# Longer scan lines in a four-layer convolution kernel: x1, gates and x2 as one DMA each, and a depthwise convolution without pad columns

## The chip, the cores and the metric

One core of a Trainium2 chip. The metric is the device time of one execution in microseconds (us). The kernel before ran three times: 9723.03, 9721.81 and 9717.28 us, median 9721.81.

## The reference, cut to what matters

x has 16 images of 32 channels and 256 x 256 pixels, float32. Four layers follow each other, each adding its result to x. The change is in layers 1 and 2:

```python
# layer 1: four gated scans over the group-normalised x, then a 1x1 convolution and a ReLU
out[0] = x[0]; out[i] = relu(w[i-1] * out[i-1] + x[i])     # left, right, up, down; w = sigmoid(weights), the same for all b and c
x = x + relu(einsum('bkhw,ck->bchw', concat([lc, rc, uc, dc]), conv_w) + conv_b)
# layer 2: a 3x3 depthwise convolution (zero padding) of the group-normalised x,
# its weights from a small MLP on the channel means of each image
x = x + conv(gn(x), kernels[b, c, 3, 3])
```

## The kernel before

The program runs stages one after the other: setup, spectrum, mixing, inverse (layer 0), the vertical scans, then for each of four groups of 4 images the function `scan_depthwise_phase` (the horizontal scans of this group, and, from the second group on, the depthwise convolution of the group before it), a last depthwise stage, and the gate and attention layer. Only `scan_depthwise_phase` and the small `kernels_phase` are touched.

**Tiling.** An image's 256 rows are four quarters of 64 rows, a quarter is cut into 8 chunks of 8 rows. A step is one chunk index of one image, in all quarters: 128 partitions x 2048 float32, or 1 MB. A phase has 32 steps, ordered so that the 4 images share one chunk (`chunk(n) = n // 4`), and so one set of gates. Before, a partition is (row pair j, channel), with the four quarters side by side in it, 512 elements each. So a load is four DMAs, one for each row pair j, of 32 partitions with four runs of 2 KB (`rows`, L883).

**Queues of one step n.** SP issues all loads in one order (L932 to L940): `load_x(n+2)` (waits until x2 of step n-2 is stored and `count(n-2)` is over), at every fourth step `load_gates` for the next chunk (two directions, 1 MB each), `load_rows(n+1)`, the convolution's input `tile` (waits for `conved`: the convolution n has read the single tile buffer), and `load_pb(n+1)`, the vertical scans' result (waits for the forward mix of step n). POOL issues the stores of x2 (`store_x2`) and of the convolution's output (`store_x3`). ACT runs `rectify(n-1)`, `normalise(n+1)`, `unload(n)` (which reads the convolution out of PSUM and sums it), `count(n-1)` (two passes that sum x2 and its square). VectorE (DVE) runs four scans of 128 x 2048 a step, two for each direction, with `add(n-1)`, which adds the layer's result to x, between the directions.

**TensorE's order** (L1153 to L1160) is `backward(n-1)`, the first two of the nine taps (`EARLY`), `turn(n-1)`, which transposes the rectified result for `add(n-1)`, the other seven taps, and `forward(n)`. A tap is 16 matmuls of 32x32 tiles over two rows of 256. `add(n-1)` waits for `turn(n-1)`, and so for the early taps and for `tile`. The tile's rows have a pitch of 264 floats, with one column of the image's mean on both sides. The mean stands for the zero padding since the convolution reads the unnormalised x; `shift` takes it off again.

Of the kernel before, what the change touches and what calls it, by code (L numbers as in the profile page):

```python
# [12 lines left out]
P = 128  # L13
C = 32
# [831 lines left out]
EARLY = 2  # L846


def scan_depthwise_phase(nc, top, tag, b0, x1, pb, gates, io, norm, x2, mv2, dw):
# [6 lines left out]
    with Phase(nc) as mem:  # L856
        sb = lambda n, s: mem.enter_context(nc.sbuf_tensor(tag + n, s, F32))
        gt = sb("gate", [P, 2, 2, Q, 512])
        x_in, xn = sb("x_in", [P, 4, Q, 512]), sb("xn", [P, 2, CE])
        pb_in = sb("pb_in", [P, Q * Q, 2 * QR])  # L860
# [22 lines left out]
        rows = lambda v, at, b, k, j: bass.AP(v.tensor, at + b * (C * HW) + (k * RC + 2 * j) * W, [[HW, C], [QR * W, Q], [1, 512]])  # L883
        with nc.Block() as block:
            @block.sync
            def _(sp):
                def load_gates(k):
                    if k >= 2:
                        sp.wait_ge(step, 8 * GI * (k - 1))
                    for d in range(2):  # L890
                        for j in range(Q):
                            sp.dma_start(gt[C * j:C * j + C, k % 2, d, :, :],
                                         bass.AP(gates.tensor, d * HW + (k * RC + 2 * j) * W, [[0, C], [QR * W, Q], [1, 512]])
                                         ).then_inc(gate_full[k % 2], 16)

                def load_x(n):
                    if n >= 4:
                        sp.wait_ge(x2_out[n % 4], 64 * (n // 4))
# [44 lines left out]
            def _(pool):  # L943
                def store_x2(n):
                    pool.wait_ge(added, n + 1)
                    for j in range(Q):
                        pool.dma_start(rows(x2, W, image(n), chunk(n), j), x_in[C * j:C * j + C, n % 4, :, :]).then_inc(x2_out[n % 4], 16)  # L947

                def store_x3(n):
                    pool.wait_ge(evac, n + 1)  # L950
                    for j in range(Q):
                        pool.dma_start(rows(dw["x3"], 0, dw["b0"] + n // ND, n % ND, j), out[C * j:C * j + C, n % 2, :, :]).then_inc(o_out[n % 2], 16)
# [7 lines left out]
                for s in range(4):  # L960
                    pool.wait_ge(x2_out[s], 64 * (STEPS // 4))
# [5 lines left out]
            def _(act):  # L967
                def normalise(n):
                    b = image(n)
                    act.wait_ge(x_full[n % 4], 64 * (n // 4 + 1))  # L970
                    if n >= 2:
                        act.wait_ge(step, 8 * (n - 1))
                    act.activation(xn[:, n % 2, :], flat(x_in[:, n % 4, :, :]), ACT.Identity,
# [8 lines left out]
                def count(n):  # L982
# [4 lines left out]
                    act.activation(seen[:, :], flat(x_in[:, n % 4, :, :]), ACT.Identity, bias=neg[:, i:i + 1],  # L987
                                   accum_out=sums[:, i, 0, k:k + 1]).then_inc(summed, 1)
                    act.wait_ge(summed, n + 1)
                    act.activation(seen[:, :], flat(x_in[:, n % 4, :, :]), ACT.Square, bias=neg[:, i:i + 1],  # L990
# [29 lines left out]
            @block.vector  # L1020
            def _(dve):
# [3 lines left out]
                def scans(n, d):  # L1025
                    at = 8 * n + 4 * d
                    g, xs = flat(gt[:, chunk(n) % 2, d, :, :]), xn[:, n % 2, :]
# [10 lines left out]
                def add(n):  # L1038
                    dve.wait_ge(back, n + 1)
                    xs = flat(x_in[:, n % 4, :, :])  # L1040
                    dve.tensor_tensor(xs, xs, flat(ps[:, :, :]), ALU.add).then_inc(added, 1)  # L1041

                def prepare(n):
# [7 lines left out]
                    if k == 0:  # L1051
                        dve.tensor_tensor(diag[:, :, :], eye[:, :].unsqueeze(1).to_broadcast([P, TAPS, C]),
                                          dw["kern"][:, e, :].unsqueeze(2).to_broadcast([P, TAPS, C]), ALU.mult)
                        dve.tensor_copy(tile[:, :, COL - 1:COL + W + 1:W + 1], m.unsqueeze(2).to_broadcast([P, RD + 2, 2]))
                        dve.tensor_copy(tile[0:C, 0, COL:COL + W], m[0:C, :].to_broadcast([C, W])).then_inc(prepared, 1)
                    else:
                        dve.tensor_copy(tile[P - C:P, RD + 1, COL:COL + W], m[P - C:P, :].to_broadcast([C, W])).then_inc(prepared, 1)
# [6 lines left out]
                for n in range(STEPS):  # L1064
                    if n % GI == 0:
                        k = chunk(n)
                        dve.wait_ge(gate_full[k % 2], 128 * (k // 2 + 1))
# [28 lines left out]
            def _(pe):  # L1096
# [10 lines left out]
                def forward(n, start):  # L1107
# [3 lines left out]
                    for g in range(Q):  # L1111
                        for j in range(Q):
                            nc.tensor.matmul(ps[C * g:C * g + C, j, :].rearrange("p (r q l) -> p r q l", q=Q, l=QR), eye[C * j:C * j + C, :],
                                             pb_in[C * j:C * j + C, Q * g:Q * g + Q, :].rearrange("p q (r l) -> p r q l", l=QR),
# [18 lines left out]
                def taps(n, t0, t1, start):  # L1133
# [5 lines left out]
                    for tap in range(t0, t1):  # L1139
                        dy, dx = tap // 3, tap % 3  # L1140
                        for j in range(Q):
                            for q in range(Q):
                                row = 2 * j + dy
                                last = nc.tensor.matmul(ps_d[C * j:C * j + C, q, :].rearrange("p (r w) -> p r w", w=W), diag[C * q:C * q + C, tap, :],  # L1144
                                                        tile[C * q:C * q + C, row:row + 2, COL - 1 + dx:COL - 1 + dx + W],
                                                        start=(tap == 0), stop=(tap == TAPS - 1), tile_position=(C * q, C * j))
# [3 lines left out]
                if dw is not None:  # L1150
                    taps(0, 0, TAPS, True)
# [13 lines left out]
def kernels_phase(nc, top, tag, NB, mv, norm, io, kern, shift, shift_near):  # L1165


    with Phase(nc) as mem:
# [7 lines left out]
        with nc.Block() as block:  # L1176
# [6 lines left out]
            def _(dve):  # L1183
# [12 lines left out]
                ch.then(dve.tensor_reduce(total[:, :], kern, AX.X, ALU.add))  # L1196
                ch.then(dve.scalar_tensor_tensor(shift, total[:, :], -1.0, norm[:, :, 2], ALU.mult, ALU.mult))
# [550 lines left out]
def program(nc, NB, io, y):  # L1748
# [9 lines left out]
    with ExitStack() as top:  # L1758
# [25 lines left out]
        with ExitStack() as dyn:  # L1784
            kern = dyn.enter_context(nc.sbuf_tensor("kern", [P, NB, TAPS], F32))
            shift, shift_near = (dyn.enter_context(nc.sbuf_tensor(n, [P, NB], F32)) for n in ("shift", "shift_near"))
            part = lambda b: slice(b, b + GI)
            for b in range(0, NB, GI):
                before = None
                if b:  # L1790
                    p = part(b - GI)
                    before = {"b0": b - GI, "kern": kern[:, p, :], "shift": shift[:, p], "shift_near": shift_near[:, p],
# [4 lines left out]
                kernels_phase(nc, top, f"kn{b}_", GI, mv2[:, p, :], norm2[:, p, :], io, kern[:, p, :], shift[:, p], shift_near[:, p])  # L1797
# [64 lines left out]
```

## Time and profile before

| | us |
|---|---|
| median of 3 runs | 9721.81 |
| the profiled execution | 9720.09 |
| its span in the trace | 9718.4 |
| DVE busy | 7586.3 |
| PE busy | 7369.5 |
| ACT busy | 3984.0 |

The span is the time from the first to the last instruction. DVE is busy for 78% of it and PE for 76%, so neither alone is the bound over the whole; each stage has its own. The four calls of `scan_depthwise_phase` are in the stretches from 3991, 4711, 5551 and 6381 us. Where a row of the timeline ends in square brackets, they hold the time that the engine sat idle before it and what released it. SPq stands for the queue of DMA issues on SP: the time in its rows is that of issuing, not of the transfer.

### The profile page before, as it was taken

The numbers are of one execution on the slowest core, as the hardware profiler recorded it, in microseconds if no ns is written. First come the engines' busy times: TensorE is split into PE (matmuls) and PEld (weight loads), VectorE is DVE, ScalarE is ACT, GpSimd is POOL, SyncE is SP. The second block draws the span as 40 slices with busy tenths as digits, with TensorE's granted clock in tenths as the row PEclk, the third lists the DMA queues.
The fourth block names the chain that finished last, engine by engine and source line by source line (L and its number), as shares of the span: only waits on it lengthen the run. The fifth ranks groups of instructions, "written<-read, shape, count | busy, mean of one in ns | idle before, by whom it ended". The sixth has DMA issues, their size and how long they took to land. (4 is left out here: it accounts for less than half of the span.)

```text
span 9718.4 us, 262885 instructions
## 1 busy us (share of the span) xinstructions
PE 7369.5 (76%) x114118; PEld 3890.5 (40%) x114118; DVE 7586.3 (78%) x6593; ACT 3984.0 (41%) x2886; POOL 1054.0 (11%) x1557
## 2 busy tenths in 40 slices
PE   8868885888888888544577577757779488888887
PEld 4553332333333333111344344434446245555554
DVE  7647776999999999799688688868852577777773
ACT  4410002444444444333345344535432355555553
POOL 0001110000000000010111111111110022222222
PEclk9979997999999999766789799979889799999999
DMA  9769997778788797788799899989979499999998
GB/s 324 244 184 350 349 316 173 224 207 244 221 215 233 213 238 214 177 179 172 169 244 254 185 246 253 248 190 254 248 182 242 87 165 172 167 170 169 170 173 130
DMA packets 1841601, 2087.93 MB, mean 215 GB/s; under 512 B 720966, under 2 KB 1475340, under 8 KB 1816716
## 3 DMA queue, kind: packets, MB, share of 16 engines
q1 hardware_dynamic: 1607564, 1534.59, 66.4%
q0 software_dynamic: 182016, 512.34, 20.7%
q10 hardware_dynamic: 51712, 37.76, 1.3%
q8 instruction: 87, 1.43, 0.1%
q14 instruction: 222, 1.82, 0.1%
HBM read 1390.67 MB, written 693.64 MB: 214 GB/s over the span
## 5 line engine op out<-in xcount | busy, mean ns | idle before, releaser
L1144 PE MATMUL sd_ps_d<-sd_tile,sd_diag 32*32 32x512 f32 x27648 | 1117.0, 662 | 568.6 <-DMA sd_tile<-x 555.6
L700 PE MATMUL ve_ps<-ve_S,held_w_dir 128*128 128x512 f32 x2048 | 1148.7, 644 | 493.5 <-DVE ve_S L686 489.3
L675 DVE TENSOR_TENSOR_SCAN ve_S<-ve_gate,ve_xn 128x1024 f32<-128x1024 f32 x512 | 1145.4, 2279 | 74.2 <-DMA ve_gate<-gates 46.3
L1030 DVE TENSOR_TENSOR_SCAN sd_S<-sd_gate,sd_xn 128x2048 f32<-128x2048 f32 x256 | 1131.5, 4420 | 45.5 <-PE sd_ps L1103 36.4
L681 DVE TENSOR_TENSOR_SCAN ve_M<-ve_gate,ve_S 128x1024 f32<-128x1024 f32 x512 | 1145.4, 2279 | 2.9 <-DVE ve_S L678 2.8
L1034 DVE TENSOR_TENSOR_SCAN sd_M<-sd_gate,sd_S 128x2048 f32<-128x2048 f32 x256 | 1132.7, 4425 | 8.8
L701 PE MATMUL ve_ps<-ve_M,held_w_neg 128*128 128x512 f32 x2048 | 1116.0, 628 | 0.0
L1592 PE MATMUL ga_ps<-ga_rows,ga_w_att 32*32 32x512 f32 x28672 | 1020.5, 616 | 110.1 <-DMA ga_rows<-maps 83.3
L784 ACT ACTIVATE ve_img<-ve_ps 128x1024 f32<-128x1024 f32 x256 | 492.2, 1923 | 1329.0 <-PE ve_ps L701 1329.0
L1144 PEld LDWEIGHTS sd_ps_d<-sd_tile,sd_diag 32*32 32x32 f32 x27648 | 649.5, 108 | 940.7 <-issue 780.8
L700 PEld LDWEIGHTS ve_ps<-ve_S,held_w_dir 128*128 128x128 f32 x2048 | 394.1, 202 | 1113.6 <-issue 609.5
L1592 PEld LDWEIGHTS ga_ps<-ga_rows,ga_w_att 32*32 32x32 f32 x28672 | 572.0, 104 | 476.8 <-issue 292.9
L947 POOL DMA_DIRECT2D x<-sd_x_in x512 | 275.8, 570 | 4481.8 <-DVE sd_x_in L1041 4478.5
L1526 POOL DMA_DIRECT2D y<-ga_o x512 | 448.7, 1247 | 2081.6 <-DVE ga_o L1731 2009.0
L998 ACT ACTIVATE sd_out<-sd_ps_d,shift 128x2048 f32<-128x2048 f32 x96 | 189.0, 1969 | 1117.8 <-PE sd_ps_d L1144 1117.8
L701 PEld LDWEIGHTS ve_ps<-ve_M,held_w_neg 128*128 128x128 f32 x2048 | 414.2, 202 | 537.6 <-issue 537.6
L597 PE MATMUL iv_psI<-iv_fw,iv_Z 128*128 128x512 f32 x1024 | 545.4, 683 | 101.1 <-DVE iv_xin L641 88.5
L1103 PE MATMUL sd_ps<-sd_S,sd_w_pos 32*32 32x512 f32 x8192 | 411.0, 663 | 244.3 <-DVE sd_S L1036 244.2
L795 ACT ACTIVATE ve_xn<-ve_img,ve_coef 128x1024 f32<-128x1024 f32 x256 | 555.0, 2168 | 88.4 <-DMA ve_img<-x 40.7
L1723 DVE TENSOR_REDUCE ga_cmT<-ga_psT 128x16 f32<-128x512 f32 x512 | 329.7, 686 | 328.9 <-PE ga_psT L1559 328.8
L1041 DVE TENSOR_TENSOR sd_x_in<-sd_x_in,sd_ps 128x2048 f32<-128x2048 f32 x128 | 292.4, 2285 | 301.1 <-PE sd_ps L1129 300.9
L1103 PE MATMUL sd_ps<-sd_M,sd_w_neg 32*32 32x512 f32 x8192 | 475.1, 658 | 0.9 <-issue 0.8
(188 smaller groups left out, 10075.8 us busy)
## 6 DMA issues: line engine op xcount, KB each, us to landing
ve_gate<-gates SPq DMA_DIRECT2D x518, 512.0 KB, 5.5
sp_xin<-x SPq DMA_DIRECT2D x128, 1024.0 KB
iv_xin<-x SPq DMA_DIRECT2D x128, 1024.0 KB, 15.5
x<-iv_xin POOLq DMA_DIRECT2D x128, 1024.0 KB, 8.9
ve_img<-x SPq DMA_DIRECT2D x64, 2048.0 KB
pb<-ve_img SPq DMA_DIRECT2D x64, 2048.0 KB
sd_x_in<-x SPq DMA_DIRECT2D x512, 256.0 KB, 8.4
sd_pb_in<-pb SPq DMA_DIRECT2D x512, 256.0 KB
```

Source lines behind the costliest of these rows:

```text
L597: last = nc.tensor.matmul(psI[:, (2 * op) % 4 + h, :, :].rearrange("p o w -> p (o w)"), Z[:, u, op, h * P:(h + 1) * P], fw[:, :, :].rearra ...
L675: dve.tensor_tensor_scan(flat(S[:, d, :], r), flat(gate[d], r), flat(xn, r), 0.0, ALU.mult, ALU.add).then_inc(step, 1)
L681: last = dve.tensor_tensor_scan(flat(M[:, d, :], r), flat(gate[d], r), flat(S[:, d, :], r), 0.0, ALU.mult, ALU.min)
L700: nc.tensor.matmul(out, w_pos[:, first + d, :], S[:, d, e], start=(d == 0 and extra is None), stop=False)
L701: last = nc.tensor.matmul(out, w_neg[:, first + d, :], M[:, d, e], start=False, stop=(d == 1))
L784: act.activation(img[:, u, :, j * LN:(j + 1) * LN].rearrange("p h l -> p l h"), ps[:, j % 4, :, :].rearrange("p k (l r) -> p (k l) r", r=H ...
L795: act.activation(xn[:, k % 2, :].rearrange("p (l r) -> p l r", r=H), img[:, u, :, k * LN:(k + 1) * LN].rearrange("p h l -> p l h"), ACT.Id ...
L1030: dve.tensor_tensor_scan(order(S[:, d, :], d), order(g, d), order(xs, d), 0.0, ALU.mult, ALU.add).then_inc(step, 1)
L1034: dve.tensor_tensor_scan(order(M[:, d, :], d), order(g, d), order(S[:, d, :], d), 0.0, ALU.mult, ALU.min).then_inc(step, 1)
L1103: last = nc.tensor.matmul(ps[C * g:C * g + C, j, :], w[C * j:C * j + C, :], src[C * j:C * j + C, 512 * g:512 * g + 512], start=start, stop ...
L1144: last = nc.tensor.matmul(ps_d[C * j:C * j + C, q, :].rearrange("p (r w) -> p r w", w=W), diag[C * q:C * q + C, tap, :], tile[C * q:C * q ...
L1592: last = nc.tensor.matmul(ps[C * j:C * j + C, q, :].rearrange("p (r w) -> p r w", w=W), w_att[C * q:C * q + C, d, :], rows[C * q:C * q + C ...
```

## The change

In the scan a partition is now (quarter, channel) and holds 8 whole rows, 8 KB in one run. The load of x1, the load of the gates of one direction and the store of x2 are one DMA of 128 partitions each, with the quarter as the outer dimension of the DRAM side (4 steps of quarter, 32 of channel, 8 KB). The load of pb remains four DMAs, now with runs of 2 KB instead of 512 bytes. The convolution's tile has no pad columns, so that its rows lie next to each other; the outer columns are left out of the side taps, and 16 matmuls of two rows by two columns (`edge`: column sums of the weights, times the mean) add what the pads gave. The first tap is now the middle column, which writes all of PSUM. ACT counts step n-2 ahead of `unload(n)` instead of step n-1 after it. `kernels_phase` has two more small DVE instructions. The semaphore counts follow (16 for 64, 32 for 128).

```diff
+ORDER = ((0, 1), (0, 0), (0, 2), (1, 0), (1, 1), (1, 2), (2, 0), (2, 2), (2, 1))
...
-        gt = sb("gate", [P, 2, 2, Q, 512])
-        x_in, xn = sb("x_in", [P, 4, Q, 512]), sb("xn", [P, 2, CE])
-        pb_in = sb("pb_in", [P, Q * Q, 2 * QR])
+        gt = sb("gate", [P, 2, 2, CE])
+        x_in, xn = sb("x_in", [P, 4, CE]), sb("xn", [P, 2, CE])
+        pb_in = sb("pb_in", [P, Q, RC * QR])
...
-            tile, out = sb("tile", [P, RD + 2, PITCH]), sb("out", [P, 2, Q, 512])
-            diag = sb("diag", [P, TAPS, C])
+            tile, out = sb("tile", [P, RD + 2, W]), sb("out", [P, 2, Q, 512])
+            diag, edge = sb("diag", [P, TAPS, C]), sb("edge", [P, 2, 2])
...
-        rows = lambda v, at, b, k, j: bass.AP(v.tensor, at + b * (C * HW) + (k * RC + 2 * j) * W, [[HW, C], [QR * W, Q], [1, 512]])
+        rows = lambda v, at, b, k: bass.AP(v.tensor, at + b * (C * HW) + k * RC * W, [[QR * W, Q], [HW, C], [1, CE]])
...
                     for d in range(2):
-                        for j in range(Q):
-                            sp.dma_start(gt[C * j:C * j + C, k % 2, d, :, :],
-                                         bass.AP(gates.tensor, d * HW + (k * RC + 2 * j) * W, [[0, C], [QR * W, Q], [1, 512]])
-                                         ).then_inc(gate_full[k % 2], 16)
+                        sp.dma_start(gt[:, k % 2, d, :],
+                                     bass.AP(gates.tensor, d * HW + k * RC * W, [[QR * W, Q], [0, C], [1, CE]])).then_inc(gate_full[k % 2], 16)
...
-                    for j in range(Q):
-                        sp.dma_start(x_in[C * j:C * j + C, n % 4, :, :], rows(x1, 0, image(n), chunk(n), j)).then_inc(x_full[n % 4], 16)
+                    sp.dma_start(x_in[:, n % 4, :], rows(x1, 0, image(n), chunk(n))).then_inc(x_full[n % 4], 16)
...
-                    for j in range(Q):
-                        sp.dma_start(pb_in[C * j:C * j + C, :, :],
-                                     bass.AP(pb.tensor, image(n) * (C * HW) + (chunk(n) * RC + 2 * j) * QR,
-                                             [[HW, C], [QR * QR, Q * Q], [1, 2 * QR]])).then_inc(pb_full, 16)
+                    for g in range(Q):
+                        sp.dma_start(pb_in[C * g:C * g + C, :, :],
+                                     bass.AP(pb.tensor, image(n) * (C * HW) + g * (Q * QR * QR) + chunk(n) * (RC * QR),
+                                             [[HW, C], [QR * QR, Q], [1, RC * QR]])).then_inc(pb_full, 16)
...
-                        sp.dma_start(tile[C * q:C * q + C, r0:r1, COL:COL + W], src).then_inc(d_full, 16)
+                        sp.dma_start(tile[C * q:C * q + C, r0:r1, :], src).then_inc(d_full, 16)
...
-                    for j in range(Q):
-                        pool.dma_start(rows(x2, W, image(n), chunk(n), j), x_in[C * j:C * j + C, n % 4, :, :]).then_inc(x2_out[n % 4], 16)
+                    pool.dma_start(rows(x2, W, image(n), chunk(n)), x_in[:, n % 4, :]).then_inc(x2_out[n % 4], 16)
...
+                    if n >= 2:
+                        count(n - 2)
                     if dw is not None:
                         unload(n)
-                    if n >= 1:
-                        count(n - 1)
                 rectify(STEPS - 1)
+                count(STEPS - 2)
                 count(STEPS - 1)
...
-                    for tap in range(t0, t1):
-                        dy, dx = tap // 3, tap % 3
+                    for at in range(t0, t1):
+                        dy, dx = ORDER[at]
+                        c0, c1 = (1 if dx == 0 else 0), (W - 1 if dx == 2 else W)
...
+                    if t0 == 0:
+                        for j in range(Q):
+                            for q in range(Q):
+                                nc.tensor.matmul(ps_d[C * j:C * j + C, q, :].rearrange("p (r w) -> p r w", w=W)[:, :, 0:W:W - 1],
+                                                 eye[C * q:C * q + C, :], edge[C * q:C * q + C, :, :],
+                                                 start=False, stop=False, tile_position=(C * q, C * j))
...
-                    taps(0, 0, TAPS, True)
+                    taps(0, 0, EARLY, True)
+                    taps(0, EARLY, TAPS, True)
...
+                ch.then(dve.tensor_reduce(edge, kern.rearrange("p b (y x) -> p b x y", x=3), AX.X, ALU.add))
+                ch.then(dve.tensor_tensor(edge, edge, norm[:, :, 2].unsqueeze(2).to_broadcast([P, NB, 3]), ALU.mult))
```

The coefficient load of the mixing stage, which the change leaves alone, is quoted since the prediction comes back to it (L416 to L418; KQ is 4, and a run is 4 KB):

```python
for a, n in enumerate(("coeff_real", "coeff_imag")):
    sp.dma_start(coef[:, u, a, :, :],
                 io[n][:, g, :, :, :].rearrange("r (q n) j c -> q r (n j c)", q=KQ)).then_inc(c_full[u], 16)
```

## Rows read from the trace of the kernel before

**Rows 1.** Windows of the first and second scan phase: span, engines' busy time, PEclk, DMA, GB/s.

```profile
4010.00:4675.00 665.00, 330.76 (x6144) 100.72 (x6144) 644.37 (x290) 256.49 (x188) 66.84 (x124) 0.66 0.83 170
4730.00:5500.00 770.00, 565.43 (x15219) 350.89 (x15222) 649.72 (x304) 372.23 (x308) 133.54 (x248) 0.89 1.05 243
```

**Rows 2.** Waits in the second scan phase, 4730 to 5520, of DVE and of PE.

```profile
DVE sd_x_in L1041 <- PE sd_ps L1129: 102.8, 24, 11.9
PE sd_ps_d L1144 <- DMA sd_tile<-x: 187.0, 32, 32.7
```

**Rows 3.** Timeline of DVE, second scan phase: the step before the last, then the last step of a group of four.

```profile
5166.03 2.29 DVE L1041 TENSOR_TENSOR sd_x_in<-sd_x_in,sd_ps 128x2048 f32<-128x2048 f32 x1 [11.63 <-PE sd_ps L1129]
...
5232.19 2.29 DVE L1041 TENSOR_TENSOR sd_x_in<-sd_x_in,sd_ps 128x2048 f32<-128x2048 f32 x1 [2.88 <-PE sd_ps L1129]
5262.50 2.29 DVE L1041 TENSOR_TENSOR sd_x_in<-sd_x_in,sd_ps 128x2048 f32<-128x2048 f32 x1 [9.64 <-PE sd_ps L1129]
```

**Rows 4.** Timeline of SP's DMA issues in the second scan phase.

```profile
5204.40 4.14 SPq L901 DMA_DIRECT2D sd_x_in<-x  x4
5215.74 2.16 SPq L919 DMA_DIRECT2D sd_tile<-x  x4
...
5229.69 3.91 SPq L892 DMA_DIRECT2D sd_gate<-gates  x8
5239.61 5.17 SPq L919 DMA_DIRECT2D sd_tile<-x  x4
...
5269.91 1.91 SPq L919 DMA_DIRECT2D sd_tile<-x  x4
```

**Rows 5.** Timeline of PE and ACT in the same stretch.

```profile
5207.90 7.48 PE L1144 MATMUL sd_ps_d<-sd_tile,sd_diag 32*32 32x512 f32 x215
...
5219.80 1.99 ACT L987 ACTIVATE sd_seen<-sd_x_in,sd_neg 128x2048 f32<-128x2048 f32 x1
...
5225.77 2.09 ACT L973 ACTIVATE sd_xn<-sd_x_in,early_norm_h 128x2048 f32<-128x2048 f32 x1
...
5227.21 3.83 PE L1144 MATMUL sd_ps_d<-sd_tile,sd_diag 32*32 32x512 f32 x64 [4.68 <-DMA sd_tile<-x]
...
5244.63 1.48 PE L1103 MATMUL sd_ps<-sd_M,sd_w_neg 32*32 32x512 f32 x32
...
5257.02 4.04 PE L1144 MATMUL sd_ps_d<-sd_tile,sd_diag 32*32 32x512 f32 x62 [10.91 <-DMA sd_tile<-x]
```

**Rows 6.** Issues and bytes of DMA groups: times issued, KB each, median us to landing.

```profile
sd_x_in<-x SPq DMA_DIRECT2D x512, 256.0 KB, 8.4
...
sd_tile<-x SPq DMA_DIRECT2D x360, 320.0 KB
```

**Rows 7.** Mixing stage: timeline of SP (issue of the fourth coefficient load) and of PE.

```profile
497.88 11.75 SPq L417 DMA_DIRECT2D mx_coef<-coeff_imag  x1
...
522.71 0.79 PE L464 MATMUL mx_psW<-mx_p_re,mx_coef 128*128 128x128 f32 x2 [52.94 <-DMA mx_coef<-coeff_imag]
```

**Rows 8.** Windows of the spectrum stage and of the mixing stage, columns as in rows 1.

```profile
100.00:300.00 200.00, 200.00 (x1259) 116.46 (x1257) 155.58 (x257) 94.95 (x102) 0.00 (x0) 1.00 1.06 336
...
545.00:550.00 5.00, 5.00 (x63) 4.78 (x62) 2.40 (x4) 2.41 (x3) 0.00 (x0) 1.00 0.26 104
```

**Rows 9.** The costliest small matmuls of the trace: four columns, from the groups by line.

```profile
L1210 PE MATMUL kn_ps<-kn_hid,kn_w2q 128*128 128x4 f32 x72 | 21.1, 363 | 9.6 <-DVE kn_b2q L1192 9.6
```

**Rows 10.** Timeline of PE in the first scan phase: forward mix, its end, the next one.

```profile
4043.04 2.02 PE L1113 MATMUL sd_ps<-sd_pb_in,sd_eye 32*32 32x512 f32 x32 [3.94 <-DVE sd_x_in L1041]
...
4046.43 1.58 PE L1103 MATMUL sd_ps<-sd_M,sd_w_neg 32*32 32x512 f32 x32
...
4063.51 2.02 PE L1113 MATMUL sd_ps<-sd_pb_in,sd_eye 32*32 32x512 f32 x32 [3.94 <-DVE sd_x_in L1041]
```

**Rows 11.** Start of the second scan phase: first issue on SP, first scan on DVE.

```profile
4711.09 2.51 SPq L901 DMA_DIRECT2D sd_x_in<-x  x4
...
4733.24 4.42 DVE L1030 TENSOR_TENSOR_SCAN sd_S<-sd_gate,sd_xn 128x2048 f32<-128x2048 f32 x1 [1.66 <-ACT sd_xn L973]
```

More of the change, by code:

```diff
@@ L951, in store_x3 @@
                     for j in range(Q):
-                        pool.dma_start(rows(dw["x3"], 0, dw["b0"] + n // ND, n % ND, j), out[C * j:C * j + C, n % 2, :, :]).then_inc(o_out[n % 2], 16)
+                        pool.dma_start(pairs(dw["x3"], dw["b0"] + n // ND, n % ND, j), out[C * j:C * j + C, n % 2, :, :]).then_inc(o_out[n % 2], 16)
                 for n in range(STEPS):
@@ L960, in _ @@
                 for s in range(4):
[L961 removed]
+                    pool.wait_ge(x2_out[s], 16 * (STEPS // 4))
                 if dw is not None:
@@ L969, in normalise @@
                     b = image(n)
-                    act.wait_ge(x_full[n % 4], 64 * (n // 4 + 1))
+                    act.wait_ge(x_full[n % 4], 16 * (n // 4 + 1))
                     if n >= 2:
                         act.wait_ge(step, 8 * (n - 1))
-                    act.activation(xn[:, n % 2, :], flat(x_in[:, n % 4, :, :]), ACT.Identity,
+                    act.activation(xn[:, n % 2, :], x_in[:, n % 4, :], ACT.Identity,
                                    scale=norm[:, b, 0:1], bias=norm[:, b, 1:2]).then_inc(xn_ready, 1)
@@ L1026, in scans @@
                     at = 8 * n + 4 * d
-                    g, xs = flat(gt[:, chunk(n) % 2, d, :, :]), xn[:, n % 2, :]
+                    g, xs = gt[:, chunk(n) % 2, d, :], xn[:, n % 2, :]
                     if n >= 1:
@@ L1053, in prepare @@
                                           dw["kern"][:, e, :].unsqueeze(2).to_broadcast([P, TAPS, C]), ALU.mult)
-                        dve.tensor_copy(tile[:, :, COL - 1:COL + W + 1:W + 1], m.unsqueeze(2).to_broadcast([P, RD + 2, 2]))
-                        dve.tensor_copy(tile[0:C, 0, COL:COL + W], m[0:C, :].to_broadcast([C, W])).then_inc(prepared, 1)
+                        dve.tensor_copy(edge[:, :, :], dw["edge"][:, e, 0:3:2].unsqueeze(1).to_broadcast([P, 2, 2]))
+                        dve.tensor_copy(tile[0:C, 0, :], m[0:C, :].to_broadcast([C, W])).then_inc(prepared, 1)
                     else:
-                        dve.tensor_copy(tile[P - C:P, RD + 1, COL:COL + W], m[P - C:P, :].to_broadcast([C, W])).then_inc(prepared, 1)
+                        dve.tensor_copy(tile[P - C:P, RD + 1, :], m[P - C:P, :].to_broadcast([C, W])).then_inc(prepared, 1)
                 dve.wait_ge(small, 16 * (2 * Q + 1))
@@ L1143, in taps @@
                                 row = 2 * j + dy
-                                last = nc.tensor.matmul(ps_d[C * j:C * j + C, q, :].rearrange("p (r w) -> p r w", w=W), diag[C * q:C * q + C, tap, :],
-                                                        tile[C * q:C * q + C, row:row + 2, COL - 1 + dx:COL - 1 + dx + W],
-                                                        start=(tap == 0), stop=(tap == TAPS - 1), tile_position=(C * q, C * j))
+                                last = nc.tensor.matmul(ps_d[C * j:C * j + C, q, :].rearrange("p (r w) -> p r w", w=W)[:, :, c0:c1],
+                                                        diag[C * q:C * q + C, 3 * dy + dx, :],
+                                                        tile[C * q:C * q + C, row:row + 2, c0 + dx - 1:c1 + dx - 1],
+                                                        start=(at == 0), stop=(at == TAPS - 1), tile_position=(C * q, C * j))
+                    if t0 == 0:
[4 more added lines that the diff above has]
+                                                 start=False, stop=False, tile_position=(C * q, C * j))
                     if t1 == TAPS:
@@ L1162, in _, with kernels_phase @@
                 turn(STEPS - 1)
-def kernels_phase(nc, top, tag, NB, mv, norm, io, kern, shift, shift_near):
+def kernels_phase(nc, top, tag, NB, mv, norm, io, kern, shift, shift_near, edge):
     with Phase(nc) as mem:
@@ L1786, in program @@
             shift, shift_near = (dyn.enter_context(nc.sbuf_tensor(n, [P, NB], F32)) for n in ("shift", "shift_near"))
+            edge = dyn.enter_context(nc.sbuf_tensor("edge", [P, NB, 3], F32))
             part = lambda b: slice(b, b + GI)
@@ L1791, in program @@
                     p = part(b - GI)
-                    before = {"b0": b - GI, "kern": kern[:, p, :], "shift": shift[:, p], "shift_near": shift_near[:, p],
+                    before = {"b0": b - GI, "kern": kern[:, p, :], "shift": shift[:, p], "shift_near": shift_near[:, p], "edge": edge[:, p, :],
                               "mean": norm2[:, p, 2], "x3": y, "mv3": mv3[:, p, :]}
@@ L1796, in program @@
                 stats_from_quarters(nc, top, f"st2_{b}_", GI, mv2[:, p, :], t["avg_jc"], t["avg_jc"], norm2[:, p, :])
-                kernels_phase(nc, top, f"kn{b}_", GI, mv2[:, p, :], norm2[:, p, :], io, kern[:, p, :], shift[:, p], shift_near[:, p])
+                kernels_phase(nc, top, f"kn{b}_", GI, mv2[:, p, :], norm2[:, p, :], io, kern[:, p, :], shift[:, p], shift_near[:, p], edge[:, p, :])
             p = part(NB - GI)
```

13 lines of the change are left out of this document (7 added, 6 removed).

## The prediction

> **What bounds the kernel now.** I read the windows by stage first, to see which stage the change can move: the first scan phase, which has no convolution, keeps DVE busy for 644 of 665 us, while the second, with the convolution, needs 770 us for the same scans, and moves 243 GB/s at a DMA share of 1.05 [rows 1]. The third and fourth phases repeat the second. The waits say who is late: DVE waits 102.8 us for the transpose behind the early taps, and these wait 187.0 us for the DMA of `tile` [rows 2]. The order of time shows the loop. A convolution ends and SP issues the next tile load at 5215.74; its taps start at 5227.21, 11.5 us later, and the next convolution ends at 5239.61 [rows 4, 5]. Behind a load of gates the same way takes 17.4 us, 5239.61 to 5257.02 [rows 4, 5]. So a step lasts as long as the tile's way, about 11 us, plus 12.9 us from the first tap to the end of the convolution (5257.02 to 5269.91), unless the scans last longer. Four steps take 96.5 us (5166.03 to 5262.50), the one behind the gates 30.3 of them and the other three 22.1 each [rows 3]. In the first phase a step is 20.5 us (4043.04 to 4063.51) and DVE sets it [rows 1, 10].
>
> What counts is how fast a tile arrives, and what stands ahead of it on the DMA engines.
>
> **The new form of DMA.** Loads of x, loads of gates and stores of x2 get a DRAM side whose outer dimension is the quarter, 4 steps long. One DMA of the kernel before has this form already: the coefficient load of the mixing stage, 128 partitions, 4 steps by 32 by a run of 4 KB. Four of them are 2 MB. PE waits 52.9 us until the first pair has landed, and the fourth holds SP's queue for 11.75 us [rows 7]. While only such loads run, the DMA share is 0.26, at 104 GB/s; the spectrum stage, whose loads have partitions as the outer dimension, gets 336 GB/s at 1.06 [rows 8]. A share of 0.26 with work queued is four of sixteen engines at full rate, 26 GB/s each. The runs of 4 KB aren't what is slow, since each busy engine moves 26 GB/s against the 21 of the spectrum stage (336 / 16). So I take it that a DMA of this form runs on four engines, and that it is the same four for SP's loads, as the share stays at 0.26 with several queued.
>
> The Trainium skill ("DMA: Bandwidth & Descriptors", section "Why a DMA increments its semaphore by 16 and not by 1") says so too: a DMA uses the largest number of engines, up to 16, that divides the slowest dimension of both sides, for SP's DMAs the lowest-numbered. By that rule the trace agrees, with its 0.26.
>
> **Prices.** 1 MB at 104 GB/s is 10.1 us on the four engines: a load of x 10.1, the gates of a chunk 20.2, a store of x2 10.1. What still goes over all sixteen engines costs each of them its sixteenth at 26 GB/s: pb and the convolution's output (1 MB each) 2.5 us, the tile (four of 320 KB, [rows 6]) 3.2.
>
> POOL's store of x2 in this form no row shows. Bounds: spread over sixteen engines, 2.5 us on each; always on the engines of SP's loads, 10.1. I take four engines that change from store to store, 10.1 in one of four steps, which is 2.5 a step as well, but in one piece.
>
> The work of the four engines in four steps is then 40.4 (x) + 20.2 (gates) + 10 (pb) + 12.8 (tile) + 10 (output) + 10.1 (x2) = 103.5 us, against 96.5 us that four steps take now. Even without any wait they can't keep today's pace.
>
> **The step with the convolution.** The 16 edge matmuls are 32 instructions, as a matmul is two here (64 for the two early taps of 16, [rows 5]). Large taps follow each other every 35 ns (7.48 / 215, [rows 5]), and the smallest matmuls of the trace take 290 ns (21.1 / 72, [rows 9]), but with a full 128x128 weight load each. So 0 to 9.3 us a step; I take 1.1 (32 x 35 ns), since the form of the tile is that of the taps. It stands ahead of `turn`, in the loop: first tap to end becomes 14.0.
>
> Backward mix n-1 ends 18.9 us after the taps of the step before started (5227.21 to 5246.11, [rows 5]), with the edges 20.0. Then ACT rectifies and normalises and, by the new order, only now counts. Two counts, rectify and normalise are 8.1 us (5219.80 to 5227.86, [rows 5]). So the load of x goes out 28.1 us after the last taps started, where before it went out ahead of rectify (5204.40, 11.3 us before the tile, [rows 4]). In a step of length T that is T - 14.1 before the tile's issue, 8.4 us for T = 22.5. In a normal step x (10.1) holds the four engines some 2 us longer than the tile's issue, and the tile still comes within today's 11.5: 22.5 us a step, between DVE's 20.5 and 22.1 + 1.1. Moving the count frees ACT for rectify sooner, but `turn` behind it still waits for the early taps; and it puts two passes ahead of `unload`, which waits for the convolution's end 8.4 us later anyway. That is the cover, and it is gone where a step is shorter than 14.1 us.
>
> In a step with gates x and gates hold the four engines for 30.3 us from x's issue; the tile's quarter behind them needs 3.2, and 2 us for start and landing (my estimate: 8.4 us to landing [rows 6] less what a load of 1 MB needs at 243 GB/s and its neighbours). The next taps start 35.5 us after x's issue, and x is issued 28.1 - 22.5 = 5.6 us after the current taps' start: T = 41.1, not 30.3.
>
> Four steps: 41.1 + 3 x 22.5 = 108.6. The store of x2 that falls on the four engines finds them taken for 93.4 of these; of its 10.1 I let 4 show: 112.6, or 16.1 more than now. Seven groups a phase load gates within the loop, three phases: 21 x 16.1 = 338 us. The eighth group stays as it is.
>
> **The first phase.** pb(n+1) goes out when the forward mix ends (4048.01) and is wanted at 4063.51, 15.5 us later [rows 10]. x, behind the count, goes out some 5 us before it (estimate). In a step with gates pb's share is through at -5 + 30.3 + 2.5 + 2 = 30 us, 14 late. Between none and all of the 14 is DVE's loss; I take 10, nearer the upper end, as DVE needs the mix only at its next first scan, a few us later. Seven times: 70 us. In the other steps x is done in time (7.6 us).
>
> **Starts.** SP issues x, gates, then the small tables and pb; DVE's first scan is at 22.2 us (4711.09 to 4733.24, [rows 11]). With x and gates on four engines the tables land behind 30.3 us and the scan follows some 4 us later: 34, so 12 more, four times 48 us.
>
> **At nothing:** nine fewer DMA issues at a start and three fewer per load, hidden behind the transfers they wait for; POOL's issues, which have room between two adds; two small DVE instructions in each of four kernel stages; pb in 2 KB runs instead of 512 B, and the tile's longer runs, both sped up, but on twelve engines that are no longer the bound. The end of a phase gets one count, beneath the last turn and add.
>
> **Sum.** 338 + 70 + 48 = 456 us. The profiled execution is 9720.09, 1.7 below the median, so the same sum holds for both: 10,180 us.
>
> **The rivals.**
> - *Better transfers.* If the new loads use all sixteen engines, only the gain remains: the tile lands sooner and DVE sets the step. At most three times 102.8 us of waits go [rows 2], less a last wait in each phase and what the edges add: some 260, and 9,460 us. For it: longer runs and a DMA share of 1.05 [rows 1]. Against: the coefficient load, the same form [rows 7, 8]. The Trainium skill ("DMA: Bandwidth & Descriptors", section "Rules for kernel authors") speaks for this rival with one rule, 128 partitions and a megabyte in one DMA for the most bandwidth; the trace agrees only where the outer dimension is the partitions. 0.09.
> - *The queue hides in its own shadow.* Four engines, but the tile's delay and the gates overlap fully, so that only their work counts: 103.5 - 96.5 = 7 us a group, 147 us, with 48 at the starts 9,915 us. Decided by whether the gates can move behind the tile; SP's order speaks against it. 0.11.
> - *x2 on the same four engines.* Then 103.5 + 30.3 = 133.8 us a group with the convolution: 37.3 x 21 = 783; first phase 40.4 + 20.2 + 10 + 40.4 = 111 for 82: 29 x 7 = 203; with 48 it is 10,750 us. 0.08.
> - *No change:* pace and waits cancel, 9,720 us. 0.02.
>
> **How the numbers follow.** The forecast has 0.70, its own range about 10,000 to 10,450 (edges, the 4 us of x2, the 10 us of pb). The range 9,870 to 10,700 takes in the shadow and most of a pinned x2, and leaves out the faster case, no change and the tail above: some 0.17. A measurement here tells about 0.2%, 20 us, from no change. Faster 0.09, the same 0.02, slower 0.89.
>
> **What would show it.** Right: in the second phase, a DMA share near 0.5 (four engines at 103.5 of 112.6 us, twelve at 42.9) and some 210 GB/s; the tile's wait above 187 us, near 30 us in each fourth step; a step pattern of about 41 and 22; in the first phase DVE stalls once in four steps with PE waiting for pb. Wrong: a share that stays near 1 at more than 243 GB/s and steps of 20.5 (better transfers), or gaps in every step (x2 pinned). Edge matmuls of over 3 us would show the price of the small ones wrong.

## The result and the profile after

The changed kernel takes 11,130.91 us (median of 4 runs) against 9,722.42 beside it: ratio 1.1446, 95% interval 1.1425 to 1.1468. The direction was forecast, the size was not: 1,408 us slower where the sum said 460, outside the range. The profiled execution took 11,129.58 us, its span is 11,127.9, and TensorE's mean granted clock 0.837 of full speed (before 0.891).

Windows of the first and second scan phase after, columns as in [rows 1]:

```profile
4037.00:5016.00 979.00, 305.99 (x6144) 113.36 (x6144) 648.11 (x290) 256.71 (x189) 20.74 (x31) 0.60 0.41 115
5072.00:6202.00 1130.00, 595.36 (x16384) 331.61 (x16384) 655.81 (x307) 385.15 (x317) 90.65 (x159) 0.76 0.57 169
```

DVE's busy time is close to that of before (644 and 650), 648 and 656 us, but spread over 979 and 1,130. The DMA share fell from 1.05 to 0.57 and the bytes per second with it: less is moved at a time, and DVE, PE and ACT wait for it. The waits of the two phases, PE in the second, DVE in the second, and PE in the first:

```profile
PE sd_ps_d L1144 <- DMA sd_tile<-x: 513.9, 32, 56.2
...
DVE sd_x_in L1040 <- PE sd_ps L1128: 428.3, 32, 35.4
...
PE sd_ps L1112 <- DMA sd_pb_in<-pb: 575.9, 24, 73.8
```

The wait for `tile` was 187.0 and DVE's 102.8 [rows 2]. From the first to the last add a phase takes 946 us (before 634) without the convolution, and 1,028, 1,020 and 1,022 (736, 726, 729) with it; from a phase's last add to the next one's first 158, 161 and 157 us pass (100, 104, 104). That is 312 + 878 + 169 us; the start of the first phase brings 26 more, and some 24 come behind the last phase's last add. Four steps, and the issues and taps in them (timeline of DVE, SP and PE in the second phase, to be set against [rows 3 to 5]):

```profile
5615.63 2.29 DVE L1040 TENSOR_TENSOR sd_x_in<-sd_x_in,sd_ps 128x2048 f32<-128x2048 f32 x1 [9.24 <-PE sd_ps L1128]
...
5640.27 4.07 PE L1144 MATMUL sd_ps_d<-sd_tile,sd_diag 32*32 32x512 f32 x64 [10.73 <-DMA sd_tile<-x]
5640.61 0.56 SPq L900 DMA_DIRECT2D sd_x_in<-x  x1
...
5643.65 0.98 PE L1151 MATMUL sd_ps_d<-sd_edge,sd_eye 32*32 32x4 f32 x32
...
5646.18 2.29 DVE L1040 TENSOR_TENSOR sd_x_in<-sd_x_in,sd_ps 128x2048 f32<-128x2048 f32 x1 [9.54 <-PE sd_ps L1128]
...
5653.56 6.11 SPq L918 DMA_DIRECT2D sd_tile<-x  x4
...
5670.36 4.07 PE L1144 MATMUL sd_ps_d<-sd_tile,sd_diag 32*32 32x512 f32 x64 [10.26 <-DMA sd_tile<-x]
...
5672.32 1.07 SPq L893 DMA_DIRECT2D sd_gate<-gates  x2
...
5676.60 2.29 DVE L1040 TENSOR_TENSOR sd_x_in<-sd_x_in,sd_ps 128x2048 f32<-128x2048 f32 x1 [9.22 <-PE sd_ps L1128]
...
5683.98 5.95 SPq L918 DMA_DIRECT2D sd_tile<-x  x4
5689.97 14.46 SPq L906 DMA_DIRECT2D sd_pb_in<-pb  x4
...
5721.42 4.07 PE L1144 MATMUL sd_ps_d<-sd_tile,sd_diag 32*32 32x512 f32 x64 [30.91 <-DMA sd_tile<-x]
...
5727.72 2.29 DVE L1040 TENSOR_TENSOR sd_x_in<-sd_x_in,sd_ps 128x2048 f32<-128x2048 f32 x1 [30.44 <-PE sd_ps L1128]
...
5755.40 2.29 DVE L1040 TENSOR_TENSOR sd_x_in<-sd_x_in,sd_ps 128x2048 f32<-128x2048 f32 x1 [6.65 <-PE sd_ps L1128]
```

Four steps take 139.8 us: three of 27.7 to 30.6 and the gate step of 51.1. The loop is the one of the prediction: in a normal step the tile's way is 16.8 us (5653.56 to 5670.36; before 11.5), and first tap to end of convolution 13.3 (5640.27 to 5653.56; forecast 14.0). The edge matmuls take 0.98 us. Behind the gates the way is 37.4 us. The lower clock is not what costs here: the 13.3 us hold 0.98 of edges, and before it was 12.9. The loss is in when a tile, pb or x arrives. Windows of the 13 us ahead of a normal tile, of its way, and of the last 11 us of the way behind the gates:

```profile
5640.00:5653.00 13.00, 12.73 (x358) 7.37 (x365) 6.71 (x4) 0.00 (x0) 0.70 (x1) 0.80 0.32 88
5653.50:5670.30 16.80, 5.54 (x156) 2.66 (x144) 13.70 (x9) 12.14 (x10) 2.16 (x4) 0.76 0.90 246
...
5710.00:5721.00 11.00, 0.00 (x0) 0.00 (x0) 0.00 (x0) 0.00 (x0) 0.00 (x0) 0.50 0.25 100
```

In a normal step little moves while x is under way almost alone (share 0.32), and then the tile, pb and both stores crowd together (0.90). Behind the gates it is the four engines: by the trace's packets 96 of the tile's 128 rows have started by 5699, and the other 32, a quarter, only from 5714 on, at a share of 0.25.

### The profile page after: what moved, and what is told of

It reads as the page before. It is cut to its first block and busy times, and to the rows that moved or that the text cites. A ratio compares the mean times of both kernels' runs of the same rounds, so it can differ in the third digit from the quotient of the medians.

```text
span 11127.9 us, 268077 instructions
## 1 busy us (share of the span) xinstructions
PE 7433.2 (67%) x117190; PEld 3859.1 (35%) x117190; DVE 7592.6 (68%) x6601; ACT 3992.7 (36%) x2886; POOL 866.4 (8%) x1173
## 5 line engine op out<-in xcount | busy, mean ns | idle before, releaser
L1144 PE MATMUL sd_ps_d<-sd_tile,sd_diag 32*32 32x510 f32 (+1 forms) x27648 | 1130.7, 693 | 1523.2 <-DMA sd_tile<-x 1523.2
L1144 PEld LDWEIGHTS sd_ps_d<-sd_tile,sd_diag 32*32 32x32 f32 x27648 | 574.1, 110 | 1996.6 <-issue 1810.1
L1112 PE MATMUL sd_ps<-sd_pb_in,sd_eye 32*32 32x512 f32 x4096 | 242.1, 710 | 625.3 <-DMA sd_pb_in<-pb 575.9
L945 POOL DMA_DIRECT2D x<-sd_x_in x128 | 88.4, 691 | 5859.9 <-DVE sd_x_in L1040 3127.2
```

## The experiments

"Wide" means four DMAs, one a quarter, with 32 channels as the outer dimension and the same runs of 8 KB; "narrow" is the change's one DMA with the quarter outermost.

**One transfer made wide.** For the store of x2 (for x and gates alike, with counts of 64 and 128):

```diff
-pool.dma_start(rows(x2, W, image(n), chunk(n)), x_in[:, n % 4, :]).then_inc(x2_out[n % 4], 16)
+for q in range(Q):
+    pool.dma_start(quarter(x2, W, image(n), chunk(n), q), x_in[C * q:C * q + C, n % 4, :]).then_inc(x2_out[n % 4], 16)
```

x2 wide:

> The store of x2 as four DMAs of 32 partitions by 8 KB, so that all sixteen engines can serve it; loads of x and gates as in the changed kernel. Theory P (the store runs on the same four engines as SP's loads of x and gates, always): the four engines lose 40.4 of 133.8 us in four steps and keep 93.4 plus 10 us as their share of the store, 103.5; the steps fall from about 140 us a group to 105 to 115, the kernel to 10,000 to 10,300 us. Theory R (the store changes its engines from one to the next, the excess comes from elsewhere): only some 8 us of four steps go, the kernel stays above 10,800 us.

x wide:

> The load of x as four DMAs of 32 partitions by 8 KB; gates and the store of x2 as in the changed kernel. Theory P: x2 and gates still share four engines, 133.8 - 30.3 = 103.5 us in four steps; 10,000 to 10,300 us, about as with the wide store. Theory R: of the four-step loads only the gates stay on SP's engines, 20.2 + 10.1 of a rotating store, 73 us in four steps: the scans set the step but for the gates, 9,600 to 9,900 us.

Gates wide:

> The gates as eight DMAs of 32 partitions by 8 KB; x and the store of x2 as in the changed kernel. Theory P: 133.8 - 20.2 + 5 = 118.6 us in four steps, even steps of 28 to 30 us with no long one: 10,400 to 10,700 us. Theory R: steps of 22.5 us without the long one, 9,700 to 9,900 us.

All three wide:

> x, gates and the store of x2 all as DMAs of 32 partitions by 8 KB; all else as in the changed kernel. If the four engines are the whole loss (theories P and R alike): DVE sets the steps, 20.5 to 22 us, 9,400 to 9,600 us, faster than the kernel before. If the count ahead of unload or the edge matmuls cost too: at or above 9,700 us.

Measured: 11,084, 10,918 and 10,873 us (ratios 1.1396, 1.1225, 1.1179), and with all three 9,686.77 (0.9964, interval 0.9948 to 0.9979), between its two expectations. Theory P misses all three single runs; R fits the first alone, as x wide and gates wide stay some 1,000 us above its ranges. So the narrow form accounts for the whole loss, and yet widening any one transfer returns only 47 to 257 of 1,444 us. A sum of work on four engines can't do that.

**One transfer left narrow,** the other two wide.

> As the kernel with all three wide (9687 us), but the store of x2 alone as one DMA with the quarter outermost. Theory S (only the sum of the work on the four engines counts): they have 40.4 + 52.8 as their share of the rest, 93 us in four steps with the convolution and 58 in the first phase, under today's pace; within 100 us of 9687. Theory Q (each such DMA stands ahead of a tile or pb on four engines and holds up every step by itself, so that the three losses overlap and don't add): 300 us or more above 9687, steps of 25 us or more with the convolution.

> As the kernel with all three wide (9687 us), but the load of x alone as one DMA with the quarter outermost. Theory S: 93 us of work in four steps, within 100 us of 9687. Theory Q: 300 us or more above 9687; the tile's wait grows in every step, the first phase hardly changes (x lands before pb is wanted).

> As the kernel with all three wide (9687 us), but the gates alone as two DMAs with the quarter outermost. Theory S: 20.2 + 58 = 78 us of work in four steps, within 50 us of 9687. Theory Q: every fourth step 15 to 20 us longer in all four phases, 28 x 15 to 20 = 420 to 560 us above 9687, the other steps unchanged.

Measured: x2 alone 10,240.82 (1.0532), x alone 10,861.26 (1.1171), gates alone 10,392.94 (1.0689). Over the all-wide version that is 554, 1,174 and 706 us, together 2,434, where the three at once cost 1,444. Each narrow transfer holds up the step by itself, and their waits overlap: theory Q, with two misses. It had the first phase hardly change with x narrow (it grew from 635 us to 874, most of it by ACT's order, below), and the gates' step 15 to 20 us longer (in the phases with the convolution it takes 54 to 60 us, where the all-wide version takes 28 to 33). How x2 and the gates do it, from the traces. x2 alone: the timeline (SP and PE) and the landing of the store from the DMA issues (to landing 5.6 us before), then a window of the first microseconds of a store, in which POOL's queue alone moves data, and SP's wait ahead of the load of x (L903) for the landing of a store, over the whole run (us in total, times, longest).

```profile
5173.45 6.19 SPq L921 DMA_DIRECT2D sd_tile<-x  x4
...
5188.76 3.86 PE L1147 MATMUL sd_ps_d<-sd_tile,sd_diag 32*32 32x512 f32 x64 [8.77 <-DMA sd_tile<-x]
```

```profile
x<-sd_x_in POOLq DMA_DIRECT2D x128, 1024.0 KB, 25.0
```

```profile
5114.80:5117.80 3.00, 3.00 (x115) 2.10 (x102) 2.96 (x1) 0.00 (x0) 0.00 (x0) 1.00 0.30 55
```

```profile
SPq L903 <- DMA x<-sd_x_in: 244.8, 85, 7.0
```

The store moves 55 GB/s there, half of the 104 of [rows 8], and lands after 25.0 us. The tile's way is 15.3 us and steps take 26 to 32 us. One path is in the waits: `load_x(n+2)` needs the buffer that the store of x2 of step n-2 reads, and so a late landing holds the load of x back, 85 times here; in the all-wide version no load of x waited for a store. How much of the 554 us is this and how much the tile's own rows behind the store on its engines, the runs do not separate. Gates alone (timeline of SP and PE, and two windows):

```profile
5140.07 1.09 SPq L894 DMA_DIRECT2D sd_gate<-gates  x2
5144.28 2.13 SPq L920 DMA_DIRECT2D sd_tile<-x  x4
5147.45 18.77 SPq L908 DMA_DIRECT2D sd_pb_in<-pb  x4
...
5186.81 4.07 PE L1147 MATMUL sd_ps_d<-sd_tile,sd_diag 32*32 32x512 f32 x64 [35.50 <-DMA sd_tile<-x]
```

```profile
5150.00:5155.00 5.00, 1.31 (x47) 0.38 (x30) 4.89 (x3) 3.65 (x2) 0.00 (x0) 1.00 1.00 179
...
5176.00:5187.00 11.00, 0.19 (x16) 0.22 (x32) 0.00 (x0) 0.00 (x0) 0.00 (x0) 0.50 0.26 95
```

The taps behind 2 MB of gates start 42.5 us after the tile's issue, not the 20.2 + 3.2 + 2 of the forecast's prices. Beside other traffic all engines are busy (1.00) at 179 GB/s: 11 GB/s for each, against 26 where only narrow loads ran [rows 8]. (That is one window; the 5 us before it moved 292 GB/s at 1.01.) At the end the share is a quarter, and again the last 32 of the tile's 128 rows move only there. And the four issues of pb hold SP's queue for 18.77 us, with the next x behind them.

**Two engines in place of four.** x as two DMAs of 64 partitions, the outer dimension 2; x2 and gates wide.

```diff
+for h in range(2):
+    sp.dma_start(x_in[2 * C * h:2 * C * h + 2 * C, n % 4, :],
+                 bass.AP(x1.tensor, image(n) * (C * HW) + (2 * h * QR + chunk(n) * RC) * W, [[QR * W, 2], [HW, C], [1, CE]])
+                 ).then_inc(x_full[n % 4], 16)
```

> As the kernel with x alone narrow, but that load cut into two DMAs of 64 partitions, with 2 instead of 4 as the outermost size. If the outermost size sets the number of engines: two engines, 20.2 us of work a step on them for x alone and 32 with their share of the rest, so steps of 32 us or more with the convolution and about 27 in the first phase, 10,800 us or more. If it doesn't (the loss is one of long runs or of single large DMAs): not slower than the kernel with x alone narrow.

Measured: 12,160.48 (1.2507), against 10,861 with one DMA of outer dimension 4 and 9,687 with four of 32. Neither the runs (8 KB in all three) nor the number of DMAs explains this order; the size of the outer dimension does. The share shows it too: where only x and the pb behind it are left to move, it is 0.12, two engines of sixteen.

```profile
4230.00:4240.00 10.00, 0.00 (x0) 0.00 (x0) 0.00 (x0) 2.05 (x2) 0.00 (x0) 0.50 0.12 48
```

**ACT's order.** The change counts step n-2 behind `normalise(n+1)`. Undone:

```diff
-if n >= 2:
-    count(n - 2)
 if dw is not None:
     unload(n)
+if n >= 1:
+    count(n - 1)
```

With x alone narrow:

> Only the load of x as one DMA, as in the run that took 10,861 us, and ACT's order of the kernel before (rectify, normalise, unload, then count of step n-1). Theory L (a loop: the new order puts count n-2 behind normalise n+1, which waits for x n+1, and the load of x n+2 waits for that count, so that only one load of x is in flight at a time; with the old order two are): the load of x n+2 goes out while x n+1 is under way, its 23 to 28 us hide, and the time falls to 9,900 to 10,200 us. Theory C (contention: the narrow load itself holds the step, by its own length and by what it slows): the order is free, as the prediction had it, and the time stays above 10,600.

The whole change:

> The whole change, but with ACT's order of the kernel before. Theory L: the loads of x overlap, and the time falls by several hundred us, to 10,300 to 10,700; it stays above the 10,393 of gates alone only if the narrow loads' work on four engines then decides. Theory C: 11,050 to 11,200, as the whole change.

All wide:

> All three transfers as DMAs of 32 partitions (9,687 us with the new order of ACT), with ACT's order of the kernel before. Theory L: with x landing in some 10 us the loop of one load does not decide, so the old order changes little: within 0.5% of 9,687, and if anything slower in the convolution, as the count then stands between unload and the next rectify. Rival: the count ahead of unload is itself a loss or a gain of over 1%.

Measured: 10,303.12 (1.0615), 558 us less than with the new order, between the two theories; 11,003.01 (1.1328), 128 less, again between them, but close to C's 11,050; and 9,581.87 (0.9863, interval 0.9847 to 0.9878), 1.1% less than with the new order, where "within 0.5%" was expected. In the whole change the load of x, freed from the count, waits for the store of x2 instead (SP's wait ahead of the load of x, L900, in the run of the whole change with the old order; with the new order it is 57 times, 97.6 us):

```profile
SPq L900 <- DMA x<-sd_x_in: 308.9, 82, 13.5
```

The loop shows in the run with x alone narrow and the new order (timeline of SP and ACT):

```profile
5398.88 0.56 SPq L902 DMA_DIRECT2D sd_x_in<-x  x1
...
5422.28 2.09 ACT L974 ACTIVATE sd_xn<-sd_x_in,early_norm_h 128x2048 f32<-128x2048 f32 x1 [3.19 <-DMA sd_x_in<-x]
...
5426.40 2.00 ACT L991 ACTIVATE sd_seen<-sd_x_in,sd_neg 128x2048 f32<-128x2048 f32 x1
...
5428.56 0.56 SPq L902 DMA_DIRECT2D sd_x_in<-x  x1
```

Load, normalise, two counting passes, next load: 29.7 us, of which the load is 23.4 (priced at 10.1). Only one load of x is under way at a time. With x alone narrow the old order also shortens the first phase from 874 to 676 us. In the all-wide versions x lands in time either way, but in these steps the new order puts its issue 5.9 us ahead of the tile's (5109.37 to 5115.28) where the old one leaves 12.7 (5089.52 to 5102.20). But for a phase's first and last step, steps with the convolution and without gates take 20.6 to 23.0 us instead of 20.6 to 21.6, and gate steps 28 to 33 instead of 25 to 29. That the nearer issue of x is the reason was not tested by itself.

**The convolution's part alone:** the kernel before with the tile without pads, the middle column first and the edge matmuls.

> The kernel before with the convolution's part of the change alone: tile rows of 256 without pads, middle column first, 16 edge matmuls. The runs show 32 edge instructions of some 30 ns each beside the taps, so about 1 us a step on the loop, 105 us at most over the three phases and the last stage; longer runs of the tile's DMA may give back a part. Prediction's step: +1.1 us a step, 9,720 to 9,830. Rival (the gain of the wide version comes from the tile): 9,680 or less. Rival (edges dear): above 9,900.

Measured: 9,672.98 (0.9956, interval 0.9942 to 0.997), so the rival: a gain of 0.4%. The edges cost 0.85 us a step (81.6 us for 3,072 instructions over 96 steps), but the tile comes sooner: over the whole run PE waits 474.3 us for it (before 555.6) and DVE 249.8 us for the transpose (before 300.9). In the two steps shown its way is 8.5 and 10.5 us (the median of all steps is 9.3, before 9.6), and most steps without gates are at DVE's 20.6 to 21.6 us.

```profile
5090.11 1.71 SPq L920 DMA_DIRECT2D sd_tile<-x  x4
5098.58 2.29 PE L1146 MATMUL sd_ps_d<-sd_tile,sd_diag 32*32 32x512 f32 x61 [1.93 <-DMA sd_tile<-x]
...
5109.73 2.88 SPq L920 DMA_DIRECT2D sd_tile<-x  x4
...
5120.21 2.29 PE L1146 MATMUL sd_ps_d<-sd_tile,sd_diag 32*32 32x512 f32 x61 [1.28 <-DMA sd_tile<-x]
```

**What is left of the miss,** with x2 wide and ACT's old order; x and gates narrow.

> The change with the store of x2 as four DMAs of 32 partitions and with ACT's order of the kernel before; the loads of x and gates stay one DMA each. So the two steps that the prediction is known to have missed (x2 on the same four engines, the order costed at nothing) are taken out. Theory F (these two are the whole miss): what is left is the forecast without x2's 4 us, 108.6 us for four steps, 10,050 to 10,200 us. Theory M (the price is also wrong: 10.1 us per MB holds only where nothing else moves, beside other traffic a packet of 8 KB takes about 600 ns in place of 309, and SP's queue is held by its own full rings): gate steps stay at 40 to 50 us and starts 30 us late, 10,500 to 10,900 us.

Measured: 10,641.57 (1.0947). Theory F falls, M's time holds: gate steps of 49 to 55 us with the convolution (M had 40 to 50), and 145 to 154 us between phases, 42 to 49 more than in the all-wide version with the old order (M had 30). Its reason for SP's held queue, full rings, no trace shows.

**The place of the gates.** In SP's loop `load_gates` moves behind `load_pb`; first with the gates alone narrow, then in the fastest version. In the third run `load_rows` moves ahead of `load_x` there.

> Only the gates as one DMA for each direction (10,393 us with the gates ahead of the tile in SP's order), now issued after the tile and pb of the same step. If what costs is the place in the queue (the tile's share on four engines stands behind the gates), the tile of the gate step is free, the gate step falls from 56 to about 25 us, and the next step takes a part: 9,850 to 10,100. If what costs is the work on the four engines, wherever it stands, the loss moves to the next step whole: 10,300 to 10,450.

> The fastest version so far (9,582 us: all transfers as DMAs of 32 partitions, the tile without pads, ACT's order of before), with the gates issued after the tile and pb. If the gate step of 26 to 29 us is the tile waiting behind 2 MB of gates, it falls to 21 to 23, seven times in each of three phases, some 100 us: 9,450 to 9,520. Rival: the gates then hold up x and the tile of the next step, and the time stays within 0.3%.

> The same version with the tile ahead of x and gates in SP's order. If queued work ahead of the tile is what the gate step pays for, it falls as in the run with the gates last: 9,450 to 9,520. Rival: x now goes out only when the convolution has ended, lands 8 us later, and normalise and the first phase gain nothing; the queue behind x is longer, 9,580 to 9,650.

Measured: 10,219.36 (1.0505), 174 us less than with the gates ahead, between the two ranges: most of the loss moves to the next step, 44 to 54 us now. And 9,581.15 (0.9848) and 9,583.17 (0.985), no better than 9,581.87: there, too, one step in four takes 23 to 30 us (a phase's first, up to 33), only another one. Both rivals' times hold. No order of the loads beat the all-wide version with ACT's old order, 1.4% faster than before; in its second phase the DMA share is 0.96 at 265 GB/s (window 4790 to 5440), which leaves little to reorder.

## Why the prediction missed

- **Four engines: right.** At the end of the tile's way behind the gates the share is 0.25, with two engines in place of four it is 0.12, and that made it slower still.
- **The price, 10.1 us per MB on the four engines: the step that failed most.** It came from a stretch without other traffic [rows 8]. Beside a tile and pb, x took 23.4 us (with x alone narrow), the store of x2 20.7 us to landing in the changed kernel, the gates' step 51 us instead of 41.1. With the other two mistakes taken out this and the starts still cost 10,642 - 9,582 = 1,060 us; the forecast without x2's part had 21 x 12.1 + 70 + 48 = 372. From the adds of the two profiled executions 760 of it lie in the three phases with the convolution (forecast 254), 116 in the first phase (70) and 166 at the starts (48).
- **x2 changes engines, 2.5 us a step: half right.** The store does change. Two windows of the changed kernel's first phase, and the queues in the second of them (q1 SP's loads, q0 POOL's store; the last column is the share of 16 engines' time):

```profile
4118.00:4120.00 2.00, 2.00 (x49) 0.76 (x31) 1.89 (x3) 0.00 (x0) 0.00 (x0) 0.61 0.45 127
4202.00:4208.00 6.00, 0.00 (x0) 0.00 (x0) 0.00 (x0) 0.00 (x0) 0.00 (x0) 0.50 0.25 108
```

```profile
q0 software_dynamic: 40, 0.33, 12.9%
q1 hardware_dynamic: 42, 0.32, 12.6%
```

  In the first, x and x2 run on separate engines, as the share of 0.45 says, in the second, gates and x2 share the same four, half each. The Trainium skill ("DMA: Bandwidth & Descriptors", section "Why a DMA increments its semaphore by 16 and not by 1") says of POOL's DMAs on fewer than sixteen engines that their engines come from a cursor that goes round; the trace agrees, with its 0.45 and 0.25. But the price was wrong: the sum charged the store only for its time on the loads' engines, one step in four, 4 us a group. Its late landing, 20.7 us, also keeps back the load of x whose buffer it reads, a wait that the prediction left out, and it delays the tile in every step, 554 us alone. And the theory tested first, x2 always on the loads' engines, fell: by it x2 wide would have returned most of the loss; it returned 47 us.
- **ACT's order held to be covered: wrong.** The prediction had the load of x n+2 wait for the count, but not the count for x n+1, through `normalise(n+1)` ahead of it. It cost 558 us with x alone narrow, 105 with all wide, and 128 in the whole change, where the wait for the store of x2 takes over.
- **First phase, 10 us per gate step: mis-sized.** 312 us over seven groups is 45 each: the step behind the gates is 54 to 61 us (the first 45), not 30.5, and the one ahead of the next gates' step 27 to 31, since pb and the next x both stand behind the gates on SP, whose queue one issue of pb holds for 24 us, and the order of ACT takes part (106 us of the 312, by the run with the old order).

```profile
4174.60 23.88 SPq L906 DMA_DIRECT2D sd_pb_in<-pb  x4
```

- **Starts, 12 us each: mis-sized.** Timeline at the second phase's start: SP, DVE's first scan, the first two taps.

```profile
5057.87 0.57 SPq L900 DMA_DIRECT2D sd_x_in<-x  x1
...
5106.00 4.42 DVE L1029 TENSOR_TENSOR_SCAN sd_S<-sd_gate,sd_xn 128x2048 f32<-128x2048 f32 x1 [1.67 <-ACT sd_xn L971]
...
5111.65 4.07 PE L1144 MATMUL sd_ps_d<-sd_tile,sd_diag 32*32 32x512 f32 x64 [56.18 <-DMA sd_tile<-x]
...
5165.37 4.07 PE L1144 MATMUL sd_ps_d<-sd_tile,sd_diag 32*32 32x512 f32 x64 [36.47 <-DMA sd_tile<-x]
```

  The first scan comes 48.1 us after the first issue, not 34; and x of steps 1 and 2 and a second set of gates, which the prediction left out, stand ahead of the second tile. That is 26 us at the first start, which has no tile, and some 56 at each of the other three, in place of 12.
- **Edges 1.1 us: right** (0.98). That the shorter tile brings nothing was wrong for the kernel before (0.4%); in the changed one it was not tested.
- **The rivals.** "Hides in its own shadow" has its mechanism in what was seen (losses overlap), not its size; "pinned" came nearest with 10,750, by a mechanism that does not hold. Of the signs named for being right, the DMA share (0.57) and the tile's wait (513.9 us) came; the steps of 41 and 22 us did not: the four shown are 51 and 28 to 31, with a wait of DVE in every step, the sign named for a pinned x2.

Open: why a narrow store beside working engines starts at 55 GB/s, why two narrow transfers on separate engines move 127 together, and why SP's queue is held at an issue of pb behind the gates; and the 24 us behind the phases.

## What to carry to other kernels

The outer dimension of a DMA's DRAM side decided here how many engines it got: four DMAs with 32 outermost beat one of 4 by 32, and that beat two with 2. A price per MB read where nothing else runs was a lower bound here; take it from a stretch as busy as the one that the transfer goes into, and charge it to whoever needs the engines that it holds. And when a pass is moved on one engine, follow its semaphore: what waits for it may be the load that the pass ahead of it waits for.

## Not expected of the hardware

A busy DMA engine is not one at a fixed rate: a share of 1.00 went with 179 GB/s in one window and 0.96 with 265 in another. Two narrow transfers moved 127 GB/s at a share of 0.45 and 108 at 0.25. A tile whose other rows were through waited 15 us for the last quarter of them. Waits that each cost 554, 1,174 and 706 us cost 1,444 together. TensorE's granted clock was 0.50, the lower level of 1.2 GHz, while it stood waiting for the tile (window 5710 to 5721 of the changed kernel), and its mean over the second phase 0.76, before 0.89 [rows 1].
